# Two-layer kernel: where the waits for constants, the first norm and the last tile's second MLP stand at the layer edge

### Which function is being tuned?

```python
x = _layernorm(x + L0_attn(x))  # x += phi(LN(x)Wq), phi(LN(x)Wk), causal linear attention, 16 heads of 64; x += gelu(LN(x)@Wf1)@Wf2
x = _layernorm(x + L0_ffn(x))   # LN, ternary w1 (128 -> 512) + b1, gelu, LN, ternary w2 (512 -> 128) + b2
x = _layernorm(x + L1_attn(x))  # h = rmsnorm(x); q, k l2-normed, 4 heads of 32, 2 kv heads, causal softmax, x + gate * out @ Wo
x = _layernorm(x + L1_ffn(x))   # three trees of 16 leaves: route by 4 comparisons, 128 -> 64 -> 128 MLP of the leaf; softmax(q k^T / sqrt(128)) v
```

### Which lines change?

TensorE waits for the loaded weights at batch 0's first `qkv`, and for the prepared constants at its first `m`, not ahead of everything. ScalarE's wait for the four memsets is taken out. VectorE runs batch 0's norm front first, then the casts, then the two memsets of KST, and waits for the prepared constants at the first `nd`. The last tile's steps get other ticks: `f1` two at a tick from -15, `f2` at -12, `x3T` at 1, `w1` two at a tick from 2, `hT` at 12, `w2` at 14.

```diff
-    when = {"wo": -24, "x2T": -16, "f1": -16, "f2": -13, "x3T": -8, "w1": -7, "hT": -1, "w2": 1}
+    when = {"wo": -24, "x2T": -16, "f1": -15, "f2": -12, "x3T": 1, "w1": 2, "hT": 12, "w2": 14}
     for st in tail.steps:
-        at(when[st[0]], ("z",) + st)
+        at(when[st[0]] + (st[1] // 2 if st[0] in ("f1", "w1") else 0), ("z",) + st)
...
             act.activation(scal[:, 3:4], scal[:, 2:3], ACT.Copy, scale=-1.0).then_inc(pre_ready, 1)
-            act.wait_ge(zeroed, 4)
...
-            for n in range(2):
-                dve.memset(KST[96:96 + NH, n, :, :].bitcast(F32), 1.0).then_inc(zeroed, 1)
+            for _ in norm_front(0):
+                pass
             dve.wait_ge(w_loaded, 16 * len(loads))
             for dst, src in ((causal[:, :], wide_causal), (causalT[:, :], wide_causalT), (upper[:, :], wide_upper), (identb[:, :], ident[:, :])):
                 dve.tensor_copy(dst, src).then_inc(pre_ready, 1)
             dve.tensor_scalar(thr[:, :], thr[:, :], -1.0, None, ALU.mult).then_inc(pre_ready, 1)
-            dve.wait_ge(pre_ready, PREPARED)
-            dve.wait_ge(zeroed, 4)
+            for n in range(2):
+                dve.memset(KST[96:96 + NH, n, :, :].bitcast(F32), 1.0).then_inc(zeroed, 1)
...
-                elif kind == "nf":
+                elif kind == "nf" and st[1]:
                     queue.append((("nf", st[1]), norm_front(st[1])))
...
+                    if b == 0:
+                        dve.wait_ge(pre_ready, PREPARED)
...
         def _(pe):
-            pe.wait_ge(w_loaded, 16 * len(loads))
-            pe.wait_ge(pre_ready, PREPARED)
-            pe.wait_ge(zeroed, 4)
...
                 elif kind == "qkv":
                     _, b, r = st
+                    if b + r == 0:
+                        pe.wait_ge(w_loaded, 16 * len(loads))
...
                 elif kind == "m":
                     _, b, j, n = st
                     _, first, width, h, heads = maxima(j)[n]
+                    if b + j + n == 0:
+                        pe.wait_ge(pre_ready, PREPARED)
+                        pe.wait_ge(zeroed, 4)
```

### What did one profiled run look like?

One profiled execution on the slowest core, in us unless ns is written; L12 is line 12 of the kernel. 1 busy time (PEld: TensorE's weight loads), 2 busy tenths in 40 slices (PEclk: granted clock), 3 DMA queues, 4 the chain that ended last, 5 costly groups with the idle time before them and its releaser, 6 DMA issues. The chain is left out here.

```text
span 2644.1 us, 59208 instructions
## 1 busy us (share of the span) xinstructions
PE 2438.0 (92%) x21124; PEld 1934.3 (73%) x21124; DVE 1810.7 (68%) x6019; ACT 1301.9 (49%) x2642; POOL 504.7 (19%) x694
## 2 busy tenths in 40 slices
PE   6999999999999999999997698888899988698998
PEld 5888888888888888888886455555456666577776
DVE  5567676767677767776766677777875537454677
ACT  4444454454444544454452466666566654354443
POOL 1000000000000000000000111111076416775451
PEclk8999999999999999999998899999999999899999
DMA  3000000000000000000010000000025672677421
GB/s 99 23 5 24 27 28 1 28 28 28 1 27 27 28 2 27 28 28 1 28 38 5 0 5 9 10 9 9 9 72 157 179 203 60 172 217 211 109 54 29
DMA packets 167532, 135.32 MB, mean 51 GB/s; under 512 B 18752, under 2 KB 156608, under 8 KB 165696
## 3 DMA queue, kind: packets, MB, share of 16 engines
q1 hardware_dynamic: 150928, 104.88, 13.8%
q0 software_dynamic: 12288, 25.19, 3.2%
q10 hardware_dynamic: 4016, 1.38, 0.2%
HBM read 91.54 MB, written 58.72 MB: 57 GB/s over the span
## 5 line engine op out<-in xcount | busy, mean ns | idle before, releaser
L380 ACT ACTIVATE region<-bank 128x512 f32<-128x512 f32 x128 | 77.3, 604 | 367.6 <-PE bank L803 367.6
L786 PE MATMUL bank<-V,PT 128*128 128x65 f32 x2048 | 257.0, 279 | 0.0
L1582 DVE TENSOR_REDUCE b_MX<-bank 128x1 f32<-128x512 f32 (+3 forms) x304 | 194.4, 655 | 76.5 <-PE bank L1725 42.7
L786 PEld LDWEIGHTS bank<-V,PT 128*128 128x128 f32 x2048 | 239.2, 192 | 8.8
L1321 ACT ACTIVATE b_PTb<-bank,b_scal 128x512 f32<-128x512 f32 x288 | 185.5, 688 | 91.6 <-PE bank L1753 50.2
L355 ACT ACTIVATE tmp<-bank 128x512 f32<-128x512 f32 x256 | 161.5, 653 | 126.4 <-PE bank L742 125.9
L317 POOL TENSOR_TENSOR hlo<-hT,hhi 128x512 fp32r<-128x512 f32 x16 | 23.8, 1487 | 912.2 <-ACTq L346 912.2
L1224 POOL DMA_INDIRECT sorted_in<-region,b_POS x192 | 185.2, 965 | 57.6 <-issue 57.0
L605 DVE TENSOR_TENSOR PT<-bank,mask 128x512 f32<-128x512 f32 x256 | 163.9, 681 | 18.7 <-PE bank L769 18.7
L1352 ACT ACTIVATE b_Pb<-bank,b_nb 128x512 f32<-128x512 f32 x128 | 86.7, 682 | 174.6 <-DVE b_nb L1644 170.2
L781 PEld LDWEIGHTS bank<-S,QT 64*128 64x128 f32 x2048 | 124.9, 187 | 50.7 <-issue 50.7
(11 more groups left out here) (254 smaller groups left out, 5965.9 us busy)
## 6 DMA issues: line engine op xcount, KB each, us to landing
region<-c_leaves SPq DMA_DIRECT2D x288, 97.0 KB
sorted_in<-c_zero SPq DMA_DIRECT2D x96, 192.0 KB, 3.5
region<-sorted_in SPq DMA_DIRECT2D x72, 256.0 KB, 3.8
sorted_out<-region SPq DMA_DIRECT2D x72, 256.0 KB, 2.9
xl<-L_attn_x SPq DMA_DIRECT2D x16, 256.0 KB, 3.2
x_mid<-region SPq DMA_DIRECT2D x16, 256.0 KB, 2.8
b_X<-x_mid SPq DMA_DIRECT2D x8, 512.0 KB, 3.8
out<-b_O SPq DMA_DIRECT2D x16, 256.0 KB, 2.6
```

What stands on the lines that cost most here:

```text
L786: ins = pe.matmul(ps[h][:, j * W:(j + 1) * W], PT[:, (2 * p + h) % 4, j, :], V[:, s % 2, 8 * half + 2 * j + h, :], start=False, stop=True, ...
L1582: freed(st, dve.tensor_reduce(mine[:, part, h:h + heads], ps, AX.X, ALU.max))
```

### What were the times without the change?

| | us |
|---|---|
| three runs: median (lowest, highest) | 2645.42 (2644.99, 2649.75) |
| the profiled execution's own time | 2645.92 |
| its span | 2644.1 |
| TensorE matmul busy | 2438.0 (92%) |
| VectorE busy | 1810.7 (68%) |
| ScalarE busy | 1301.9 (49%) |
| GpSimd busy | 504.7 (19%) |

### Did it help?

Faster: a run takes 0.77% less time than it did.

The changed kernel takes 2622.56 us, median of five runs (2620.43 to 2627.46); the kernel before takes 2644.99 us in the same comparison (2636.98 to 2649.75). The ratio is 0.9923 with a 95% interval of 0.9901 to 0.9945: 22.4 us less by the medians, 15 to 26 us by the interval. The forecast was 2633 us with 2627 to 2640 us, so the direction was right and the gain came out nearly twice as large.

The account below looks back on a forecast made before the run. The prediction took the path to follow TensorE's in-order queue, which waits for VectorE and ScalarE across the edge. 21.5 - 7.2 = 14.3 us, less 2 us for ScalarE, left about 12 us: 2633 us, range 2627 to 2640.

Parts of the forecast that it names:

- The start of the edge: Layer edge: last tile's projection starts about 1432.0 instead of 1437.3, batch 0's transposes near 1441, 12.6 us earlier.
- The second feed-forward product behind the query transposes: After batch 0's transposes: it no longer fills the wait for them; about 3 us go back, 9.5 left.
- The stretch up to batch 1's transposes: Before the first scores: two waits shrink, batch 1's transposes come near 1493 instead of 1512.5, 19.5 us earlier.
- TensorE's two long waits: 6.07 us ahead of the third transposes, 10.15 ahead of batch 1's; claimed to shrink without the hidden norm in front.
- What the moved work costs between the scores: Between scores: moved work comes back as 1.11 + 3.65 + 2.48 us of TensorE, 7.2 us in the sum.
- Two microseconds for ScalarE: Between the scores' Exps: Gelus add some four table loads, 5.1 us, plus waits for bias sums; slack leaves 2 us.
- 21.5 us at the first scores: At the first scores: gain claimed from batch 1's earlier transposes (19.5 us) and the hidden transposes gone (2.48).

### Why the gain was nearly twice the forecast

Points in the trace are counted here, where nothing else is said, from the end of phase A's last norm on VectorE, up to which the kernels have the same instructions. "Batch 2's input" is ScalarE's scaled input of batch 2, and the "first maxima" are TensorE's first product for batch 0's row maxima.

**The main cause of the gain is two separate shortenings of a stretch in which TensorE waits.** First, at the edge TensorE no longer waits for constants and batch 0's norm no longer stands behind the last tile's projection: with only these edits the kernel took 2630.97 us against 2647.66 us, and batch 2's input came 14.0 us earlier. Second, VectorE's queue has batch 1's norm ahead of the second MLP's hidden norm (the LayerNorm of its 512 wide layer): two kernels that differ only in this order (two `w1` steps moved by one tick) differ by 7.7 us at batch 2's input, about 6 us of it from the order. With the new ticks alone the kernel took 2638.49 us against 2647.66 us, and batch 2's input came 7.4 us earlier. The whole change gains 19.9 us there.

**The start of the edge: right, and 1.1 us too large.** The forecast had the projection start at once, batch 0's norm run meanwhile, and batch 0's transposes 12.6 us earlier; they are 11.5 us earlier (22.34 to 10.79 us). The missing 1.1 us are the projection's own length, 10.13 us after and 8.98 us before. The transposes now follow the projection and not the norm, for their input was complete at 1437.99 us of the span, 2.5 us ahead of them (timeline of ScalarE in the changed kernel):

```profile
1435.54 2.45 ACT L1283 ACTIVATE b_xn<-b_X,b_xscale 128x128 f32<-128x128 f32 x8 [3.30 <-DVE b_xscale L1431]
```

No run takes TensorE's waits and the norm's place apart, so the share of each in this gain is open.

**The second feed-forward product behind the query transposes: mis-sized.** No longer filling that wait, it was to give back 3 us, and it gave back 1.7: the changed kernel reaches its first maxima at 30.13 us, the same kernel with the last tile's old ticks at 28.46. With the old start of the edge the new ticks gave back 1.0 us (42.32 against 41.35). The forecast also left out that the same steps run faster with no gap in front: from batch 0's transposes to the first maxima they took 19.0 us before and 17.7 us with the old ticks and the early start, and the transposes alone 2.29 and then 1.04 us. So against before, 11.2 us are gained at this point instead of 9.5.

**The stretch up to batch 1's transposes: right in kind, too small, and this is the main miss.** The forecast had them 19.5 us earlier, that is 10 us won behind the first maxima. It was 13.6 us (39.9 to 26.4 us from first maxima to transposes). It went by TensorE's two long waits, which were to shrink because VectorE no longer has the hidden norm in front of batch 1's norm. The order does matter, as the two kernels above show. But while the wait ahead of the last tile's third transposes (`x3T`, 6.07 us) did vanish with its step, the one for batch 1's norm only went from 10.15 to 9.02 us. What shortened is the row of maxima ahead of it, because 1.11 + 3.65 us of TensorE work, the bias sums and the hidden norm left it. Windows of the changed kernel (us, busy time and count of TensorE, weight loads, VectorE, ScalarE, GpSimd, then the granted clock, DMA share and GB/s) show that VectorE is hardly ever idle there:

```profile
1459.90:1486.20 26.30, 15.32 (x92) 11.24 (x91) 24.48 (x97) 9.20 (x22) 3.65 (x12) 0.83 0.00 1
```

VectorE is busy for 24.48 of 26.30 us; before it was busy for 33.35 of 39.90 us. So 8.9 of the 13.6 us are work that left VectorE, and the other 4.7 us are time in which VectorE itself was idle. The largest such idle time before came from the wait that vanished: TensorE stood still for VectorE's norm, and then VectorE stood still for the maxima's products queued behind it (timeline of VectorE in the kernel before):

```profile
1488.89 1.89 DVE L1582 TENSOR_REDUCE b_MX<-bank 128x1 f32<-128x512 f32 x3 [3.07 <-PE bank L1729]
```

In the changed kernel VectorE does not wait for TensorE between its first maximum and batch 1's scaled input. The term that was mis-sized had to be summed by VectorE's work and by the idle time that the two engines gave each other, not by TensorE's waits alone.

**What the moved work costs between the scores: right in size, in part by luck.** 7.2 us of TensorE work (1.11 + 3.65 + 2.48) were to come back. From the first scores to batch 2's input the kernel before takes 66.1 us and the changed one 73.3: 7.3 us more. TensorE's busy time grew by 5.9 us of that (60.7 to 66.5) and its idle time by 1.4; a wait of 3.7 us for VectorE is new, and shorter ones are gone. With the four `w1` steps one to a tick the same work took 70.2 us there. Moving `x3T` and `w1` behind the scores brought no gain that can be seen: with these two put back ahead of the scores and the hidden norm still second, the kernel took 2622.78 us, and batch 2's input came 1.3 us earlier than in the changed kernel, which is within the scatter of these marks.

**Two microseconds for ScalarE: mis-sized.** The forecast took the four extra table loads and ScalarE's in-order waits as partly exposed, and booked 2 us. The loads are there (timeline of ScalarE in the changed kernel, the first two of the four):

```profile
1499.34 1.28 ACT L386 ACT_TABLE_LOAD   x1
1500.63 1.15 ACT L386 ACTIVATE region<-region 128x512 f32<-128x512 f32 x2
1501.80 1.28 ACT L1320 ACT_TABLE_LOAD   x1
1503.10 1.26 ACT L1320 ACTIVATE b_PTb<-bank,b_scal 128x512 f32<-128x512 f32 x2
```

But they hold TensorE up very little: between the first scores and batch 2's input its waits for the Exps sum to 0.6 us. With the Gelus pulled apart to four places and four loads more these waits grew to 3.9 us, and still the kernel took 2622.20 us, as a wait of 3.7 us for VectorE went away. The Trainium skill, page "ScalarE: Activation LUTs", section "What ACT_TABLE_LOAD costs", gives about 1283 ns for the load and 2.66 us with a drain for every switch; the trace agrees with the load, but the next activation starts 1.29 us after the load's start, and the load itself starts 0.02 us after the activation ahead of it ended (1499.32), so no second part is seen here and the measured 1.28 us decides.

**The sum.** 1.7 us more at the first maxima (1.1 us less at the transposes, 2.8 us more behind them), 3.6 us in the stretch of maxima, 0.4 us at the first scores and 1.9 us not lost behind them make the forecast's 12.3 us into 19.9 us. (The forecast took 21.5 us at the first scores, where its own terms, 19.5 + 2.48, give 22.0; the trace shows 27.2.) The spans of the two profiles differ by 24.4 us; 1.5 us of that arose in phase A and the remaining 3.0 us behind batch 4's input, where both kernels have the same instructions. Over seven kernels that part took 911.6 to 918.7 us, so these 3.0 us are within its scatter and nothing ties them to the change.

### What carries over to other kernels?

Where several long computations share one engine's queue, what matters most is which of them the next stage waits for: put that one first, and let what is needed late run behind it; a shift of one tick was enough to turn the order here. In a stretch where the critical engine waits again and again, sum the busy time of the engine that it waits for, and look whether that engine waits for the first one in turn: a step taken out of such a chain frees both. And beside whole times, read a small change from a mark behind the last edit: here the stretch from batch 2's to batch 4's input scattered by 1.3 us over seven kernels, where the whole rest of the span behind it scattered by 7.

### What was not expected of the hardware?

With the gap in front of batch 0's transposes gone, the granted clock was higher over the same work. Windows of the kernel before and then of the changed one, from the transposes to the first maxima (us, busy time and count of TensorE, weight loads, VectorE, ScalarE, GpSimd, then the granted clock, DMA share and GB/s):

```profile
1453.60:1472.60 19.00, 15.95 (x80) 12.05 (x81) 9.85 (x34) 12.28 (x27) 5.67 (x18) 0.89 0.00 0
```

```profile
1440.50:1459.90 19.40, 14.19 (x83) 10.46 (x81) 10.91 (x45) 11.14 (x23) 8.20 (x23) 1.00 0.00 0
```

Batch 0's eight transposes took 2.29 us after an idle time of 7.31 us, with a granted clock of 0.50 (1.2 GHz), and 1.04 us with no gap at 1.00 (2.4 GHz). The Trainium skill, page "TensorE: Matmul & The Clock Gate", section "What's actually happening", has a clock of 1.2 GHz for an idle array and 2.4 GHz for a busy one; the transposes agree with it. From their start to the last tile's `x2T` transposes it is 6.55 us before and 5.62 us after.

A shorter gap did not help the last tile's projection: it took 8.98 us where TensorE had been idle for 11.73 us, and 10.13 us where it had been idle for 6.52 us. The granted clock accounts for it. Two windows of the kernel before, and then two of the changed one, each pair from the projection's start to near its end:

```profile
1437.31:1440.60 3.29, 3.29 (x15) 3.29 (x16) 0.00 (x0) 0.00 (x0) 0.00 (x0) 0.50 0.02 5
1440.80:1446.29 5.49, 5.49 (x50) 5.30 (x48) 0.00 (x0) 0.00 (x0) 0.00 (x0) 1.00 0.00 0
```

```profile
1430.56:1436.10 5.54, 5.54 (x26) 5.54 (x27) 5.05 (x35) 2.20 (x5) 0.25 (x3) 0.50 0.14 52
1436.20:1440.69 4.49, 4.49 (x42) 4.49 (x41) 3.53 (x2) 1.79 (x7) 0.00 (x0) 0.99 0.00 0
```

Both projections started at the low level. By windows of 1 us, the one in the kernel before left it after 3.4 us and the one in the changed kernel after 5.7 us. So 2.3 us more of the latter ran at half speed, which makes about 1.2 us, and it is 1.15 us longer. Why the clock rose earlier in one than in the other is not shown.
